# Cross-attention and mixture of experts: tile 0's query from raw x, the context split in two parts, another order at the start

### What does this kernel compute?

```python
def reference(x, ctx, Wk, Wv, bv, Wq, bq, Wo, bo, router_w, router_b, w1, w3, w2):
    q = layernorm(x) @ Wq.T + bq                 # eps 1e-5
    k, v = ctx @ Wk.T, ctx @ Wv.T + bv
    probs = softmax(q @ k.T / sqrt(128))
    x = x + (probs @ v) @ Wo.T + bo
    xf = layernorm(x)                            # 1024 tokens
    gates = top 2 of softmax(xf @ router_w + router_b), made to sum to 1
    h = silu(xf @ w1[e]) * (xf @ w3[e])          # 4 experts, 512 wide
    return x + sum over e of gates[:, e] * (h @ w2[e])
```

### What does the change do?

- Tile 0's query: x of tile 0 comes transposed from the host at the end of the `front` load. The query times its standard deviation is a product with `qk_w` plus a rank-2 product of (minus the row sums of Wq, bq) times Wk with (mean, standard deviation). Its row maximum and exponential are scaled by 1/std.
- `front` goes by SyncE's queue, as its second load, and no more by ScalarE's.
- The query of batch 1 comes after the scores of tile 1; ScalarE takes it between the exponentials of tiles 0 and 1.
- The row maxima of tiles 0 and 1 are taken in 4 pieces, not 3.
- Tile 1's groups are transposed in the order 2, 3, 0, 1.
- GpSimd splits the context in two parts of 4 chunks, and rounds the keys of batch 2, which VectorE did; the sum of x and the output bias is done batch by batch; some norms move.

```diff
+            return [*range(SPLIT_G, NG), *range(SPLIT_G)] if t == 1 else range(NG)      # groups_of(t)
...
             sp.dma_start(xs[:, 0], xv[:, 0]).then_inc(x0_loaded, 16)
+            sp.dma_start(front_sb[:, :], front).then_inc(front_loaded, 16)
             sp.dma_start(xs[:, 1], xv[:, 1]).then_inc(x1_loaded, 16)
...
+            def context_halves(b):
+                pool.wait_ge(ctx_loaded[b][0], 16)
+                for i in range(2):
+                    c = slice(i * SPLIT_C // 2, (i + 1) * SPLIT_C // 2)
+                    if b >= 1:
+                        pool.wait_ge((pv_half, pv_done)[i], b)
+                    nc.gpsimd.tensor_copy(ctx_hi[:, c, :], ctx_sb[:, b % CTX_SLOTS, c, :]).then_inc(ctx_high, 1)
+                    pool.wait_ge(ctx_high, 2 * b + i + 1)
+                    nc.gpsimd.tensor_tensor(ctx_lo[:, c, :], ctx_sb[:, b % CTX_SLOTS, c, :], ctx_hi[:, c, :].bitcast(F32),
+                                            ALU.subtract).then_inc(ctx_low, 1)
...
-            context_high(0)
-            ln1(2)
-            context_low(0)
+            ctxT_halves(1, 0)
+            ctxT_halves(1, 1)
+            context_halves(0)
             router_halves()
             for b in range(1, B):
                 if b >= 2:
                     ln2(b - 2)
-                if b + 1 < B:
+                if b == 1:
+                    ctxT_halves(2, 0)
+                    ln1(2)
+                    ctxT_halves(2, 1)
+                elif b + 1 < B:
                     ctxT_low(b + 1, 0, 1)
-                if b == 1:
-                    bias_x()
                 for k in BESIDE[b]:
                     weight_low(k)
+                bias_x(b - 1)
                 if b + 2 < B:
                     ln1(b + 2)
-                context_high(b)
-                context_low(b)
+                context_halves(b)
+            bias_x(B - 1)
...
             nc.scalar.activation(qk_w[:, :], qk_ps, ACT.Copy, scale=SCALE).then_inc(qk_ready, 1)
...
+            act.wait_ge(sum_bias_made, 1)
+            nc.scalar.activation(sum_bias_row[:, :], sum_bias_ps, ACT.Copy, scale=SCALE).then_inc(sum_bias_ready, 1)
+            act.wait_ge(row_made, 1)
+            nc.scalar.activation(mean_std_row, mean_std_ps, ACT.Copy).then_inc(row_ready, 1)
+            act.wait_ge(q_made, 1)
+            nc.scalar.activation(q_whole[:, 0:P], q_ps[0], ACT.Copy).then_inc(q_first_ready, 1)
...
             exp_pieces(0, first_exped)
+            take_q(1)
             exp_pieces(1, second_exped)
...
                 if b + 1 < B:
-                    take_q(b + 1)
+                    if b == 1:
+                        take_xn1T(b + 1)
+                    else:
+                        take_q(b + 1)
...
-                nc.vector.tensor_reduce(row_max[:, t, 2:3], columns(SPLIT_A, KC), AXX, ALU.max).then_inc(dve_step, 1)
+                dve.wait_ge(third_scored, t + 1)
+                nc.vector.tensor_reduce(row_max[:, t, 2:3], columns(SPLIT_A, SPLIT_A + REST), AXX, ALU.max).then_inc(dve_step, 1)
+                dve.wait_ge(scored, 2 * t + 2)
+                nc.vector.tensor_reduce(row_max[:, t, 3:4], columns(SPLIT_A + REST, KC), AXX, ALU.max).then_inc(dve_step, 1)
...
+            def first_q():
+                pe.wait_ge(qk_ready, 1)
+                nc.tensor.matmul(q_ps[0], qk_w[:, :], x0T, start=True, stop=False)
+                pe.wait_ge(sum_bias_ready, 1)
+                pe.wait_ge(row_ready, 1)
+                nc.tensor.matmul(q_ps[0], sum_bias_row, mean_std_row, start=False, stop=True).then_inc(q_made, 1)
...
             first_score(0)
-            first_q(1)
+            second_q()
             first_score(1)
             batch1_xn1T()
             first_score(2)
             first_score(3)
-            batch1_q()
             for i in range(4):
                 second_score(i)
+            batch1_q()
             for g in range(NG):
                 fill_probsT(0, g)
             score(2, 0)
...
-                fill_probsT(2 * b - 1, 0)
+                order = groups_of(2 * b - 1)
+                fill_probsT(2 * b - 1, order[0])
                 if b == 1:
                     score(2 * b, 1)
-                fill_probsT(2 * b - 1, 1)
+                fill_probsT(2 * b - 1, order[1])
...
-                value_run(v, 6, 12)
+                if b == 1:
+                    fill_xn1T(b + 1)
+                value_run(v, 6, 8)
+                if b == 1:
+                    fill_q(b + 1)
+                value_run(v, 8, 12)
```

More of the change, by code:

```diff
@@ L102, in xattn_moe_program @@
         ones_row = sb("ones_row", [1, P])
-        front_sb = sb("front_sb", [P, 2 * D + 1])
+        front_sb = sb("front_sb", [P, 2 * D + 2 + P])
         small_sb = sb("small_sb", [P, 3 * D + 2 * E + 1])
-        wq_sb, wk_sb, bq_sb = front_sb[:, 0:D], front_sb[:, D:2 * D], front_sb[:, 2 * D:2 * D + 1]
+        wq_sb, wk_sb, bq_sb = front_sb[:, 0:D], front_sb[:, D:2 * D], front_sb[:, 2 * D + 1:2 * D + 2]
+        x0T = front_sb[:, 2 * D + 2:2 * D + 2 + P]
+        wq_sum, sum_bias = front_sb[:, 2 * D:2 * D + 1], front_sb[:, 2 * D:2 * D + 2]
         wv_sb, woT, bo_sb = small_sb[:, 0:D], small_sb[:, D:2 * D], small_sb[0:1, 2 * D:3 * D]
@@ L111, in xattn_moe_program @@
         q_bias = sb("q_bias", [P, 1])
+        sum_bias_row, mean_std_row = vo_w[0:2, :], pcT[0:2, 0:P]
+        mean_std = sb("mean_std", [P, 2])
+        mean_rstd = sb("mean_rstd", [P, 2])
+        first_rstd = sb("first_rstd", [P, 1])
+        raw_max = sb("raw_max", [P, 1])
+        half_power = sb("half_power", [P, 1])
         out_bias = sb("out_bias", [P, D])
@@ L173, in xattn_moe_program @@
         acc = [side[:, 2 * BANK:3 * BANK], side[:, 3 * BANK:4 * BANK]]
[L175 to L178, removed]
+        qk_ps, sum_bias_ps, q_bias_ps = scores[:, 0:D], scores[0:2, BANK:BANK + D], scores[:, BANK:BANK + 1]
+        mean_std_ps, second_xn1T_ps = side[0:2, BANK:BANK + P], side[:, 2 * BANK:2 * BANK + P]
+        q_ps = [scores[:, 3 * BANK:3 * BANK + P], scores[:, 0:P]]
+        batch1_xn1T_ps = scores[:, 2 * BANK:2 * BANK + S]
         a_ps = [scores[:, 0:HT], scores[:, 512:512 + HT]]
@@ L199, in xattn_moe_program @@
         pool_step = sem("pool_step")
+        std_ready = sem("std_ready")
         filled = sem("filled")
@@ L238, in first_columns, with groups_of @@
             return side[:, lo + move:hi + move]
+        def groups_of(t):
+            return [*range(SPLIT_G, NG), *range(SPLIT_G)] if t == 1 else range(NG)
         def probs_slot(t, g):
             return ("probsT_both" if t == 0 and g < SPLIT_G else "probsT_split" if g < SPLIT_G else "probsT", t, g)
-        slots = [probs_slot(0, g) for g in range(NG)]
+        slots = [("q", 1)] + [probs_slot(0, g) for g in range(NG)]
         for b in range(1, B + 1):
-            slots += [probs_slot(2 * b - 1, g) for g in range(NG)]
+            slots += [probs_slot(2 * b - 1, g) for g in groups_of(2 * b - 1)]
             if b == 1:
@@ L254, in xattn_moe_program @@
                 tile = [probs_slot(2 * b, g) for g in range(NG)]
-                if b + 1 < B:
+                if b == 1:
+                    slots += tile + [("xn1T", b + 1), ("q", b + 1)]
+                elif b + 1 < B:
                     slots += tile[:2] + [("xn1T", b + 1)] + tile[2:] + [("q", b + 1)]
@@ L405, in ln2, with ctxT_halves @@
                 normalise(1, xn2, x2[:, NJ * b:NJ * (b + 1), :], rstd2_ready, b + 1, xn2_ready)
[L407 removed]
+            def context_halves(b):
                 pool.wait_ge(ctx_loaded[b][0], 16)
[L409 to L411 removed]
+                for i in range(2):
[6 more added lines that the diff above has]
+                                            ALU.subtract).then_inc(ctx_low, 1)
+            def ctxT_halves(b, i):
+                lo, hi = ((0, SPLIT_A), (SPLIT_A, KPAD))[i]
+                pool.wait_ge((raw_first, raw_rest)[i], 16 * b)
+                nc.gpsimd.tensor_copy(ctxT_hi[:, b % 2, lo:hi], ctxT_raw[:, lo:hi]).then_inc(ctxT_high, 1)
+                ctxT_low(b, i)
             def ctxT_low(b, *parts):
@@ L449, in whole_x, with bias_x @@
                                         ALU.add).then_inc(x_added, 1)
[L451 to L458, removed]
+            def bias_x(b):
+                if b == 0:
+                    pool.wait_ge(act_took, takes(("out_bias",), "A"))
+                    pool.wait_ge(x0_loaded, 16)
+                    pool.wait_ge(x1_loaded, 16)
+                    pool.wait_ge(x_loaded, 16)
+                    pool.wait_ge(scored, 2 * NJ)
+                tiles = slice(NJ * b, NJ * (b + 1))
+                nc.gpsimd.tensor_tensor(x_bias[:, tiles, :], x_sb[:, tiles, :],
+                                        out_bias[:, :].rearrange("p (o d) -> p o d", o=1).broadcast_to([P, NJ, D]),
@@ L459, in bias_x @@
                                         ALU.add).then_inc(xbias_ready, 1)
             nc.gpsimd.memset(ident[:, :], 0.0).then_inc(pool_step, 1)
```

(137 more changed lines are left out.)

52 lines of the change are left out of this document (18 added, 34 removed).

### What does the profiler show before the change?

How to read it: one execution, slowest core, us unless ns; L and a number is a source line. 1 busy time by engine, 2 the same in 40 slices (tenths; PEclk the granted TensorE clock), 3 DMA queues, 4 the chain that set the end, 5 groups by cost and what they waited for, 6 DMA issues and landing times.

```text
span 139.3 us, 2333 instructions
## 1 busy us (share of the span) xinstructions
PE 134.3 (96%) x758; PEld 114.2 (82%) x758; DVE 93.7 (67%) x222; ACT 82.4 (59%) x170; POOL 95.7 (69%) x88
## 2 busy tenths in 40 slices
PE   7999879999999999999999999999999999999992
PEld 7866668898989899978987888888878888888992
DVE  0858994667993868337866687997845657286652
ACT  3227875765587557896156848855466355654650
POOL 2529997969469958597866755688767566656560
PEclk9999999999999999999999999999999999999999
DMA  4899498248100310340000732000006202000002
GB/s 130 252 365 396 136 361 314 62 187 250 67 0 0 88 62 0 93 138 2 0 0 7 242 135 75 2 0 0 0 7 209 94 0 75 0 0 5 0 0 75
DMA packets 7811, 13.34 MB, mean 96 GB/s; under 512 B 724, under 2 KB 4344, under 8 KB 7544
## 3 DMA queue, kind: packets, MB, share of 16 engines
q1 hardware_dynamic: 7656, 13.07, 28.0%
q10 hardware_dynamic: 144, 0.13, 0.3%
HBM read 12.66 MB, written 0.54 MB: 95 GB/s over the span
## 4 chain that ended last, share of the span: by engine, by line
PE 93%; ACT 2%; issue 2%; DVE 1%
PE scores L1097 11%; PE scores L1099 11%; PE scores L1098 11%; PE side L1122 7%; PE side L1097 7%; PE side L1099 7%; PE side L1098 7%; PE side L1200 7%; PE scores L1172 3%; PE side L1264 3%; PE scores L1173 3%; PE scores L1177 3%; PE side L1134 2%; PE scores L1146 2%; PE side L1211 1%
## 5 line engine op out<-in xcount | busy, mean ns | idle before, releaser
L505 POOL TENSOR_TENSOR probsT_lo<-probs,probsT_hi 128x512 fp32r<-128x512 f32 x20 | 25.7, 1283 | 14.0 <-ACT probsT_hi L660 14.0
L1097 PE MATMUL scores<-xn2T_hi,w_hi 128*128 128x512 f32 (+1 forms) x64 | 25.4, 397 | 0.0
L1099 PE MATMUL scores<-xn2T_hi,w_lo 128*128 128x512 f32 (+1 forms) x64 | 24.4, 382 | 0.0
L1098 PE MATMUL scores<-xn2T_lo,w_hi 128*128 128x512 f32 (+1 forms) x64 | 24.4, 381 | 0.0
L992 DVE TENSOR_TENSOR probs<-scores,probs 128x512 f32<-128x512 f32 x20 | 13.8, 691 | 12.4 <-ACT probs L654 7.0
L660 ACT ACTIVATE probsT_hi<-probs 128x512 fp32r<-128x512 f32 x20 | 12.7, 634 | 15.6 <-DVE probs L992 15.6
L505 POOL TENSOR_TENSOR probsT_lo<-ctx_sb,probsT_hi 128x512 fp32r<-128x512 f32 x10 | 13.4, 1341 | 8.5 <-ACT probsT_hi L660 8.5
L654 ACT ACTIVATE probs<-scores 128x512 f32<-128x512 f32 x31 | 18.1, 588 | 0.9 <-PE scores L1099 0.8
L565 ACT ACTIVATE probs<-scores,neg_max 128x577 f32<-128x577 f32 (+1 forms) x13 | 11.8, 910 | 4.6 <-DVE neg_max L761 4.6
L801 DVE TENSOR_TENSOR probsT_lo<-side,probsT_hi 128x512 fp32r<-128x512 f32 x14 | 9.0, 684 | 8.0 <-ACT probsT_hi L530 8.0
L1122 PE MATMUL side<-ident,probs 128*128 128x128 f32 (+1 forms) x104 | 14.0, 273 | 0.3 <-DVE probsT_lo L801 0.3
(11 more groups left out here) (181 smaller groups left out, 330.9 us busy)
## 6 DMA issues: line engine op xcount, KB each, us to landing
w_raw<-in_w_dram SPq DMA_DIRECT2D x12, 256.0 KB, 3.3
ctx_sb<-in_ctx_dram SPq DMA_DIRECT2D x4, 512.0 KB, 7.2
ctx_sb<-gates_scratch SPq DMA_DIRECT2D x2, 1024.0 KB, 4.8
ctxT_raw<-in_ctxT_dram SPq DMA_DIRECT2D x3, 512.0 KB, 4.0
ctx_sb<-in_ctx_dram SPq DMA_DIRECT2D x4, 256.0 KB
ctxT_raw<-in_ctxT_dram SPq DMA_DIRECT2D x3, 289.0 KB, 4.4
x<-in_ctxT_dram SPq DMA_DIRECT2D x2, 256.0 KB, 4.4
out_dram<-x_sb SPq DMA_DIRECT2D x4, 128.0 KB, 1.7
```

The lines of the kernel that those rows point to most:

```text
L505: nc.gpsimd.tensor_tensor(h_lo[:, n % 3, :], h_f[n % 3], h_hi[:, n % 3, :].bitcast(F32), ALU.subtract).then_inc(hl_done, 1)
L1097: nc.tensor.matmul(dst, lhs_hi, rhs_hi, start=first, stop=False)
L1098: nc.tensor.matmul(dst, lhs_hi, rhs_lo, start=False, stop=False)
L1099: return nc.tensor.matmul(dst, lhs_lo, rhs_hi, start=False, stop=last)
```

### How long did it take before?

| what | us |
|---|---|
| median of 3 runs | 141.2 (141.04 to 141.36) |
| the profiled execution's own time | 141.08 |
| its span in the profile | 139.3 |
| TensorE matmul busy | 134.3 (96%) |
| GpSimd, VectorE, ScalarE busy | 95.7 (69%), 93.7 (67%), 82.4 (59%) |
| shares of the chain that ended last | PE 93%, ACT 2%, issue 2%, DVE 1% |
| first two key loads of batch 0 (256 KB each) issued | from 1.63 |
| their median time from issue to landing | 4.4 |

### What was predicted before the run?

TensorE, without a gap once batch 0's value products begin, was taken to bound the kernel. About 0.7 us from an earlier start and 1.25 us from the order make 1.95 off 141.2: 139.3 us, between 138.5 and 140.5.

### What happened to the run time?

Run time went down by 1.5%.

The kernel after takes 139.17 us as the median of four runs (138.85 to 139.34), beside 141.27 us before (141.04 to 141.36). The ratio is 0.9851, with a 95% interval of 0.9829 to 0.9872, which is 1.8 to 2.4 us off 141.27. The profiled execution took 139.18 us and its span is 137.4 us, 1.9 us less than before.

The account below looks back on a forecast made before the run.

Parts of the forecast that it names:

- The order's size: Before the value products: transposing tile 1's groups 2 and 3 first removes TensorE's whole wait for ScalarE's copies, 1.25 us.
- The second term: Ahead of the value products: three savings of 1.1 us, some 0.7 left after ScalarE takes batch 1's query, about 0.47 us.
- The query from raw x: At the first score: tile 0's query no longer waits for normalised, transposed rows; put at 0.3 us.
- keys that arrive late: Before the first score: tile 0's keys land near 6.1 us and now stand behind the larger front load; limits the gain to 0.3 us.
- The query of batch 1: Between the score products of tiles 0 and 1: it leaves that place, 0.43 us on the chain.
- The last maximum: Tile 1's last row maximum, 0.76 us on 577 columns while ScalarE idles, is halved; worth about 0.35 us.
- GpSimd's new work: GpSimd also rounds batch 2's keys, but does a quarter of the bias sum there and halves its context; loads nearly cancel.
- the feared delay of batch 2's query: GpSimd's key rounding before batch 2's normalisation delays its query; TensorE stands still over 2 us near 26 us, time about 141.8.

Follow-up runs that it names:

- the first four experiments: Kernel before with tile 1's order alone (1.0045), and with the bank freed (0.9908); kernel after with order taken back (0.9918), with tile 0's query from normalised rows (0.9884).

### Why was the prediction right?

The time was forecast at 139.3 us and came to 139.17. The forecast said that TensorE bounds the kernel, that the change must win its time before the first value product, and that nearly all of it reaches the end. That held: the gain is 2.1 us by the medians and 1.9 us between the two profiles, and 1.63 of it had been won when the value products began. The sizes of the terms did not hold as well, and part of the closeness is luck: the forecast had 1.95 us there, 0.3 too much, and about the same came in later from places that it did not name.

The main cause is the order in which tile 1's probabilities are transposed and copied, groups 2 and 3 first. Before the change TensorE stood idle for 0.78 us ahead of the value products, waiting for ScalarE's copies; after it, it does not. With the order alone taken back in the kernel after, and the bank of the value products kept free, a wait of 0.79 us returned, the way from the first score product to the value products grew by 0.97 us, and the ratio to the kernel before went from 0.985 to 0.992. With the order alone put into the kernel before, and that bank freed, the way became 0.95 us shorter, and the ratio 0.991.

The order's size was overstated: the forecast took 1.25 us, the whole stretch of the chain from 19.02 to 20.27 us that runs through ScalarE. But the chain changes engines where the last release comes from, and TensorE was still busy with transposes until 19.5 of that stretch. The row of the value products in the timeline of before has the number, 0.78 us idle; the next product also begins about 0.17 us before the modelled end of the one ahead when it need not wait, which makes the 0.95.

The forecast also missed a condition. It named the copies of groups 2 and 3 as the only thing waited for. Put into the kernel before by itself, the order made it a little slower, ratio 1.0045: the list of transposes hands four banks round, and with groups 0 and 1 last the bank of the value products is left by group 0, which VectorE frees only after the maxima of tile 2. TensorE then waited 1.31 us. In the whole change batch 1's query takes the first place in that list, shifts the rotation by one, and group 3, which ScalarE alone reads, leaves the bank. So the move of the query, which looked like a small term, is what makes the large one possible. The forecast did not see this; that the change met the condition was luck for it.

The second term, about 0.7 us for an earlier start, the query of batch 1 out of the way and a shorter last maximum, came out at 0.67 us at the scores of tile 2. Its parts were sized wrongly. The query from raw x was put at 0.3 us, and the reason given, keys that arrive late, did not show: the first score followed at once on ScalarE's copy of the query, which ended at 6.81. With the query made from normalised rows again, the value products began at 18.77 instead of 18.69, so this part, the most laborious of the change, left 0.08 us there; what it wins at the first score (0.22 us) it pays back in the scaling by 1/std. That run as a whole lost 0.47 us by the middle of its ratio (0.988, with an interval of 0.985 to 0.992 beside 0.985 for the kernel after), and its trace lost a further 0.35 us near 39 us, where VectorE's rounding of batch 3's keys took 2.14 us instead of 1.50 while GpSimd split the context beside it. So what the query from raw x is worth in the whole kernel is left open. A scale that is one number per row makes each exponential of 512 columns 0.78 us long instead of 0.69. The Trainium skill, "ScalarE: Activation LUTs", under "What ACT_TABLE_LOAD costs", states that each such pointer operand adds about 93 ns; the trace agrees, with 0.09 us. The query of batch 1 was put at 0.43 us and is worth 0.18: with it back in its place the exponentials of tile 1 waited 0.43 us for the maximum, and when it is moved they wait for ScalarE to take it. The last maximum, in two pieces, has 0.46 us on the chain instead of 0.76; between the kernel before and the kernel after with that query back in its place, the time from tile 1's first score to its first exponential falls from 3.87 to 3.57 us. That 0.30 us is read from traces and was not run by itself.

From the first score product to the first value product the way is 13.27 us before and 11.83 after, 1.44 less. The order's 0.95, the maximum's 0.30 and the query's 0.18 make 1.43 of it; the last two together are as much as the 0.48 us for which TensorE stood idle before tile 2's scores, an idle time that is gone after the change. The other 0.19 us of the 1.63 is the earlier first score product of the two profiled executions, and the last section shows how much that moment varies.

GpSimd's new work, called nearly neutral, was so in the kernel after: with the context split in one piece TensorE did not wait for it either, in an execution that started late, and the feared delay of batch 2's query did not come, since GpSimd had normalised its rows at 25.6 us, 0.3 us before TensorE transposed them at 25.89. That margin is thin. It is not neutral in every timing: in three traces of variants of the kernel after, GpSimd's second low half of the context fell beside VectorE's rounding of batch 3's keys, that rounding took 1.94 to 2.21 us instead of 1.50, and TensorE lost 0.2 to 0.5 us near 39 us.

The lead of 1.70 us at 60 us grows to 1.91 at the end, with no new or missing wait in the chain. The same step parts all the traces: from the wait near 60 us to the last result the kernel before and its two variants take 76.06 to 76.10 us, the kernel after and its four variants 75.86 to 75.90. So 0.2 us of the gain is made in that stretch, for which the forecast had no term, and its cause is open. The medians differ by 2.10 us, 0.2 more than the profiles; the interval of the ratio, 1.8 to 2.4 us, holds both.

### What carries over to other kernels?

When a stretch of the chain of waits runs through another engine, take the idle time from the row of the engine that waits and not from the length of the stretch. When buffers are handed round in a fixed order, a change of that order also changes which one is freed last: look up who reads the buffer that the next large step writes. And a saving at the head of a chain, such as a norm folded into a later scale, has to be set against what the later steps pay for it.

### What did the runs show of the hardware that had not been expected?

TensorE's products at the start run at two paces, and the time at which the faster one begins differs from execution to execution. The column of the granted clock says 1.00, the level of 2.4 GHz, in all these windows, but the lengths say otherwise. The traces resolve this: a stretch for which a trace has no entry of the granted clock counts as 1.00, and the first entry stands only at 3.64 us in the kernel before, at 9.39 with the other order alone, at 5.75 in the kernel after and at 4.75 in the kernel after with tile 1's groups in the natural order (two of the eight traces have none at all). The same eight warming products in the kernel before and in the kernel before with the other order alone, by the timelines:

```profile
4.11 1.14 PE L1264 MATMUL side<-const-float32-0.0 128*128 128x128 f32 x8
```

```profile
4.60 2.06 PE L1268 MATMUL side<-const-float32-0.0 128*128 128x128 f32 x8
```

They take 1.14 and 2.06 us, the second near half the pace, which fits the lower level of 1.2 GHz, though TensorE had been given the same unbroken row of warming products ahead of them in both. The slow pace lasted to about 9 us there, as long as the first entry of the clock is missing, and the first score began at 8.90 instead of 7.05; in the profile with the context in one piece it lasted until after 11.79, and the first score began at 7.53. The kernel after had slow products to about 5.5 us, the one with tile 1's groups back in the natural order only to 4.5, and its first score came at 6.47 instead of 6.86 with the same code ahead of it. So the lead of 0.19 us of the first score is that of two particular executions, and two profiles are best compared by distances from a common point behind the start.

The Trainium skill, "TensorE: Matmul & The Clock Gate", under "Part 1: The HAM clock gate", states that TensorE starts at the lower rate and is released by activity, and that the moment differs from run to run, by about half a microsecond to either side. These traces agree that it differs, but not on how much: here it ranges from under 4 to over 11 us, and the measurement decides. The kernel before, timed 28 times beside the first four experiments, went from 141.02 to 143.55 us; that this spread comes from the same moment is likely, but only argued.
